# Two waits of GpSimd at tile 17 in an attention block with rotary embedding

## The chip, the cores and the metric

The kernel runs on eight cores of one Trainium2 chip, one image of the batch on each, with the same program and no exchange between them. The metric is the device time of one execution in microseconds, which is that of the slowest core.

## What is computed

Per image: 1024 tokens with 768 channels; twelve heads of 64. All in float32:

```python
h = group_norm(x, G=32)
q, k, v = split(h @ qkv_w + qkv_b)            # 12 heads of 64
q, k = rope(q), rope(k)                       # t * cos + rot_half(t) * sin
attn = softmax((q * 64 ** -0.5) @ k.T)
y = x + (attn @ v) @ proj_w + proj_b
```

## The kernel before

Channels lie on partitions, tokens along the row. The heads are taken two at a time: pairs 0 to 5. A pair has four units (two heads, two halves of 512 queries), and a unit has eight tiles of 128 keys by 512 queries, so each pair has tiles 0 to 31. Every engine goes through the same loop over pairs and tiles with an order written out by hand in tables; the engines meet through counting semaphores only. While pair p is attended, the projections and the rotary embedding of pair e = p + 1 are made in between, in pairs 0 to 4.

Precision is kept by splitting each operand of a matmul in a high part rounded to fp32r and a low part, the rest.

What each engine does for tile i of pair p:

- TensorE: the scores of tile i + 2 into one of three PSUM banks `st` (L1063, L1064), which waits for the low part of p of the tile three earlier; then jobs of the bank `by` (maxima L1106, the row of the maxima L1112, sums of a unit L1116 and L1117), some matmuls of the next pair's projections into `bx` (L1001), and the two value products `u1` (L1076, from p_hi) and `u2` (L1082, from p_lo). At the first tile of a unit, `u1` waits for VectorE's L842 and `u2` for L844.
- ScalarE: the exponential of tile i + 2 twice, rounded into one of eight slots `p_hi` (L616) and in full back to `st` (L617). Besides: the row of maxima into `qb` (L654), evacuations of projections (L630), the rounding of `q_hi` and `k_hi` (L641; k at tile 20), the rounded sum `sum_hi` (L682), and at the end of a unit the copies L672 and L675.
- VectorE: `p_lo` (L809) of tile i + 2, the maxima (L830, L837 ends a group), the low part of the weights (L798), the adds of the turned q and k (`rope_add`, L815; both halves of k at tile 19, after p_lo), the low parts of q and k (`qk_lo`, L819; k at tile 20), and at a unit's start the adds L842 and L844.
- GpSimd: it sums `p_hi` of a unit over tiles (`add_up`: L525 for the first four tiles, L530, and L538, the fold of two accumulators), takes `sum_lo` from the fold (`split_sum`, L543, at tiles 1, 9, 17 and 25 for the unit before), multiplies q and k and their turned copies by cos and sin (`rope`: L510, L511; k at tile 14) and normalises a head's output (`normalise`, L554).
- SyncE issues every DMA, in its own order. `rotate` turns raw q and k by copies to `rot`; `spread` copies the high and low parts of q and k to the operands `qa`, `qb`, `ka`, `kb` of both heads.

The waits that tie GpSimd's adds to ScalarE: ScalarE may write a slot of `p_hi` only when GpSimd has added the tile that lay in it eight tiles before,

```python
act.wait_ge(pv_done, n - KT + 1)
act.wait_ge(acc_done, (unit - 1) * 3 + max(k // 2, 1))
```

with k the number of the tile in its unit. For the first four tiles of a unit this is the unit before's L525. `add_done["k"]` counts VectorE's k adds (two for each pair), `qklo_done["k"]` its k low parts (one for each), starting with pair 0's own, made before the loop.

At tile 17 GpSimd issues `split_sum` of the unit of tiles 8 to 15, and then `add_up` for tile 18, which is the L525 of the unit of tiles 16 to 23.

Of the kernel before, what the change touches and what calls it, by code (L numbers as in the profile page):

```python
# [20 lines left out]
HALVES = N // Q  # L21
# [155 lines left out]
def build(nc, xT, wqkv, bqkv, ropeT, wp, bp, out):  # L177
# [12 lines left out]
    with ExitStack() as ctx:  # L190
# [6 lines left out]
        def sem(name):  # L197
            return ctx.enter_context(nc.semaphore(name))
# [103 lines left out]
        add_done = {o: sem(f"add_{o}_done") for o in "qk"}  # L302
        qkhi_done = {o: sem(f"{o}hi_done") for o in "qk"}
        qklo_done = {o: sem(f"{o}lo_done") for o in "qk"}
# [174 lines left out]
        def _(pool):  # L479
# [26 lines left out]
            def rope(e, o, half):  # L506

                cut = slice(half * Q, half * Q + Q)
                pool.wait_ge(rot_load[o][half], e * 64 + 64)
                g.tensor_tensor(raw[o][:, cut], raw[o][:, cut], cos2[:, cut], ALU.mult).then_inc(mul_raw_done[o], 1)  # L510
                g.tensor_tensor(rot[:, cut], rot[:, cut], sin2[:, cut], ALU.mult).then_inc(mul_rot_done[o], 1)  # L511

            def add_up(p, i):

                unit, r = p * UNITS + i // KT, i % KT // 2
                if r == 0:
                    return

                pool.wait_ge(hi_done, p * TILES + i + 2)
                if r == 1:  # L520
                    if unit:

                        pool.wait_ge(fold_done, unit)
                    for j in range(2):
                        m = g.tensor_tensor(acc[:, j], p_hi[:, j], p_hi[:, 2 + j], ALU.add)  # L525
                    m.then_inc(acc_done, 1)
                else:
                    pool.wait_ge(acc_done, unit * 3 + r - 1)
                    for j in range(2):
                        m = g.tensor_tensor(acc[:, j], acc[:, j], p_hi[:, 2 * r + j], ALU.add)  # L530
                    m.then_inc(acc_done, 1)
                if r == 3:
                    pool.wait_ge(acc_done, unit * 3 + 3)
                    if unit:

                        bank, n_before = y_bank(("sum", unit - 1))
                        pool.wait_ge(y_done[bank], n_before + 1)
                    g.tensor_tensor(acc_sum[:], acc[:, 0], acc[:, 1], ALU.add).then_inc(fold_done, 1)  # L538

            def split_sum(unit):  # L540

                pool.wait_ge(sumhi_done, unit + 1)
                g.tensor_tensor(sum_lo[:], acc_sum[:], sum_hi[:], ALU.subtract).then_inc(sumlo_done, 1)  # L543

            def normalise(unit):
                n, _, cut = sum_chain(unit)
                part = slice(unit // 2 % 2 * D, unit // 2 % 2 * D + D)

                pool.wait_ge(rb_load, n * 16 + 16)
                pool.wait_ge(u_free, unit + 1)  # L550
                for j in range(cut.stop // Q):
                    cols_j = slice(j * Q, j * Q + Q)
                    out_att = att[part, unit // UNITS, cols_j]
                    m = g.tensor_tensor(out_att, out_att, recip_b[part, cols_j], ALU.mult)  # L554
                m.then_inc(att_done, 1)
                if part.start:

                    pool.wait_ge(att_done, n + 1)
# [4 lines left out]
            for p in range(PAIRS):  # L563
                e, nxt = p + 1, p < LAST
                for i in range(TILES):
                    if i % KT == 1 and p * UNITS + i // KT:
                        split_sum(p * UNITS + i // KT - 1)
                    if p == LAST and i in GIVE_WAY:

                        pool.wait_ge(attlo_done, 2 * GIVE_WAY[i])  # L570
                    if i % 2 and i + 1 < TILES and p * UNITS + (i + 1) // KT < LAST_UNIT:
                        add_up(p, i + 1)
                    if p == LAST:
                        for t in WP_SPLIT.get(i, ()):
                            pool.wait_ge(wphi_done, t + 1)
                            g.tensor_tensor(xn_lo[:, t * C:t * C + C], wp_raw[t % len(wp_raw)], xn_hi[:, t * C:t * C + C],
                                            ALU.subtract).then_inc(wplo_done, 1)
                    if nxt:
                        for job in ROPE.get(i, ()):
                            rope(e, *job)  # L580
                    if i in NORMALISE and p * UNITS + NORMALISE[i] > 0:
                        if NORMALISE[i] < 0:

                            pool.wait_ge(fold_done, p * UNITS + 3)
                        normalise(p * UNITS + NORMALISE[i])
# [6 lines left out]
        def _(act):  # L592
# [57 lines left out]
            def minus_max_row(job):  # L650
                _, e, h, half = job
                bank, n_before = y_bank(job)
                act.wait_ge(y_done[bank], n_before + 1)
                a.copy(qb[h][D:D + 1, half * Q:half * Q + Q], by[D:D + 1, bank]).then_inc(y_free[bank], 1)  # L654
# [131 lines left out]
        def _(dve):  # L786
# [77 lines left out]
            def out_part(job):  # L864
                c, half, _, _ = job
                dve.wait_ge(x_done, X_AT["out", *job] + 1)
                r = res[c][:, half * Q:half * Q + Q]
                dve.wait_ge(res_load[c], 16)
                v.scalar_tensor_tensor(r, bx[:], bias_p[:, c:c + 1], r, ALU.add, ALU.add).then_inc(x_free, 1)
# [56 lines left out]
            for p in range(PAIRS):  # L926
                e, nxt, turned_v = p + 1, p < LAST, transposes(p)
                splits = SPLIT_W if p else FIRST_SPLIT_W
                for i in range(TILES):
# [20 lines left out]
                    if p == LAST:  # L950
                        for t in ATT_SPLIT.get(i, ()):
                            if t == 2:

                                for h in range(2):
                                    for o in "qk":
                                        dve.wait_ge(set_load[h][o], PAIRS * SET[o])
                            att_low(t)
                        for job, _, end in OUT_PLAN[i]:
                            if end == 3 * (job[3] - job[2]):
                                out_part(job)  # L960
# [292 lines left out]
```

## Time and profile before

| | us |
|---|---|
| median of 3 runs | 525.33 (525.23 to 526.61) |
| the profiled execution | 525.46 |
| its span from first to last instruction, core 0 (the slowest) | 523.7 |
| spans of cores 1 to 7 | 521.6, 522.5, 522.3, 522.6, 522.0, 521.6, 521.3 |
| granted TensorE clock, cores 0 to 7 | 0.993 to 1.000 |
| busy on core 0: TensorE matmuls, VectorE, ScalarE, GpSimd | 475.9, 415.4, 348.9, 361.4 |

The execution is longer than the span by 1.8 us, which lies around the first and the last instruction. Busy time does not hold the time in which an engine only waits for a semaphore.

### The profile page before, as it was taken

How to read it: one execution, taken by the hardware profiler on the slowest of the kernel's cores; microseconds unless marked ns; L12 is line 12 of the kernel's file. 1: busy time of each engine (PE TensorE's matmuls, PEld its weight loads, DVE VectorE, ACT ScalarE, POOL GpSimd, SP SyncE). 2: the span in 40 equal slices, each digit the busy share in tenths (PEclk: the TensorE clock that was granted, in tenths of full speed). 3: DMA queues.
4: the chain of work that ended last, by engine and by line, in shares of the span. 5: the costliest groups of instructions: out<-in, count | busy, mean ns of one | idle time of the engine just before them, and what ended most of it. 6: DMA issues, size and time to landing. Idle time of an engine off the chain costs nothing.

```text
span 523.7 us, 7024 instructions; the slowest of 8 cores (521.3 to 523.7 us)
## 1 busy us (share of the span) xinstructions
PE 475.9 (91%) x2086; PEld 368.4 (70%) x2086; DVE 415.4 (79%) x625; ACT 348.9 (67%) x606; POOL 361.4 (69%) x271
## 2 busy tenths in 40 slices
PE   0399999998999999999899999999999866999997
PEld 0288578665787777887678877778877644878785
DVE  4666478998887978879787889897798799674765
ACT  0341368878787688868777787878778885554630
POOL 5100038997759898878998599996989997635610
PEclk9999999999999999999999999999999999999999
DMA  8725820331621433413506224252245456100006
GB/s 196 216 55 133 191 75 31 74 69 41 152 68 33 121 82 79 100 45 92 121 22 152 72 70 104 60 122 80 55 88 123 127 134 201 62 1 1 21 12 240
DMA packets 24229, 48.72 MB, mean 93 GB/s; under 512 B 9344, under 2 KB 9344, under 8 KB 24192
## 3 DMA queue, kind: packets, MB, share of 16 engines
q1 hardware_dynamic: 24192, 48.28, 36.1%
q8 instruction: 17, 0.28, 0.2%
q14 instruction: 20, 0.16, 0.1%
HBM read 19.80 MB, written 3.19 MB: 44 GB/s over the span
## 4 chain that ended last, share of the span: by engine, by line
PE 64%; DVE 13%; issue 8%; ACT 8%; DMA 3%; POOL 2%; SPq 1%; ACTq 0%; DVEq 0%; POOLq 0%
PE bx L1001 15%; PE bx L1019 7%; PE by L1106 6%; PE u L1082 6%; PE st L1063 6%; PE st L1064 5%; PE u L1076 5%; PE st L1001 4%; DVE maxes L830 4%; DVE p_lo L809 3%; DMA att<-xT 2%; ACT st L617 2%; DVE raw_k L815 2%; PE st L1019 2%; PE by L1112 2%
## 5 line engine op out<-in xcount | busy, mean ns | idle before, releaser
L616 ACT ACTIVATE p_hi<-st 128x512 fp32r<-128x512 f32 x192 | 115.0, 599 | 78.9 <-PE st L1064 77.4
L809 DVE TENSOR_TENSOR p_lo<-st,p_hi 128x512 fp32r<-128x512 f32 x192 | 130.5, 683 | 22.1 <-ACT st L617 21.3
L830 DVE TENSOR_REDUCE maxes<-by 128x1 f32<-128x512 f32 x192 | 124.6, 682 | 23.8 <-PE by L1106 23.6
L530 POOL TENSOR_TENSOR acc<-acc,p_hi 128x512 f32<-128x512 f32 x92 | 127.1, 1403 | 20.2 <-ACT p_hi L616 14.9
L617 ACT ACTIVATE st<-st 128x512 f32<-128x512 f32 x192 | 114.4, 596 | 0.0
L525 POOL TENSOR_TENSOR acc<-p_hi 128x512 f32<-128x512 f32 x46 | 63.0, 1391 | 50.4 <-ACT p_hi L616 49.1
L1082 PE MATMUL u<-p_lo,vs 128*128 128x512 f32 x192 | 77.6, 404 | 6.3 <-DVE p_lo L809 4.7
L1076 PE MATMUL u<-p_hi,vs 128*128 128x512 f32 x192 | 77.2, 402 | 1.5 <-issue 1.4
L1063 PE MATMUL st<-qa,ka 128*128 128x512 f32 x192 | 75.8, 395 | 2.7 <-ACT qb L654 2.7
L1064 PE MATMUL st<-qb,kb 128*128 128x512 f32 x192 | 75.3, 392 | 0.0
L1106 PE MATMUL by<-ka,qa 128*128 128x512 f32 x184 | 64.7, 404 | 6.5 <-DVE maxes L830 5.9
L1001 PE MATMUL bx<-xn_hi,w_hi 128*128 128x512 f32 x174 | 68.5, 394 | 0.2 <-DVE w_lo L798 0.2
L1001 PE MATMUL bx<-xn_lo,w_hi 128*128 128x512 f32 x174 | 68.3, 392 | 0.0
L1001 PE MATMUL bx<-xn_hi,w_lo 128*128 128x512 f32 x174 | 68.2, 392 | 0.0
L1082 PEld LDWEIGHTS u<-p_lo,vs 128*128 128x128 f32 x192 | 36.3, 189 | 20.0 <-DVE p_lo L809 9.5
L1106 PEld LDWEIGHTS by<-ka,qa 128*128 128x128 f32 x184 | 34.5, 187 | 22.0 <-DVE maxes L830 14.5
L543 POOL TENSOR_TENSOR sum_lo<-acc_sum,sum_hi 128x512 fp32r<-128x512 f32 x23 | 30.7, 1333 | 21.3 <-ACT sum_hi L682 21.0
L1063 PEld LDWEIGHTS st<-qa,ka 128*128 128x128 f32 x192 | 36.1, 188 | 11.9 <-issue 4.9
L1076 PEld LDWEIGHTS u<-p_hi,vs 128*128 128x128 f32 x192 | 36.1, 188 | 9.6 <-issue 3.5
L1064 PEld LDWEIGHTS st<-qb,kb 128*128 128x128 f32 x192 | 36.1, 188 | 8.0
L1001 PEld LDWEIGHTS bx<-xn_hi,w_hi 128*128 128x128 f32 x174 | 32.7, 188 | 8.5 <-ACT raw_k L630 0.7
L1001 PEld LDWEIGHTS bx<-xn_hi,w_lo 128*128 128x128 f32 x174 | 32.7, 188 | 7.2
(211 smaller groups left out, 797.7 us busy)
## 6 DMA issues: line engine op xcount, KB each, us to landing
w_raw<-wqkv SPq DMA_DIRECT2D x16, 384.0 KB, 3.3
ka<-k_hi SPq DMA_DIRECT2D x24, 256.0 KB, 4.6
att<-xT SPq DMA_DIRECT2D x6, 512.0 KB, 10.5
rot<-raw_q SPq DMA_DIRECT2D x48, 64.0 KB, 2.0
qa<-q_hi SPq DMA_DIRECT2D x12, 256.0 KB, 3.0
qb<-q_hi SPq DMA_DIRECT2D x12, 256.0 KB, 3.7
qa<-raw_q SPq DMA_DIRECT2D x12, 256.0 KB, 4.3
kb<-raw_k SPq DMA_DIRECT2D x12, 256.0 KB, 4.4
```

The lines of the kernel that those rows point to most:

```text
L525: m = g.tensor_tensor(acc[:, j], p_hi[:, j], p_hi[:, 2 + j], ALU.add)
L530: m = g.tensor_tensor(acc[:, j], acc[:, j], p_hi[:, 2 * r + j], ALU.add)
L616: a.activation(p_hi[:, k], st[:, n % ST], ACT.Exp, scale=SCALE).then_inc(hi_done, 1)
L617: a.activation(st[:, n % ST], st[:, n % ST], ACT.Exp, scale=SCALE).then_inc(exp_done, 1)
L809: v.tensor_tensor(p_lo[:, n % (KT // 2)], st[:, n % ST], p_hi[:, i % KT], ALU.subtract).then_inc(lo_done, 1)
L830: v.tensor_reduce(maxes[:, i // 2, i % 2:i % 2 + 1], by[:, bank], AX.X, ALU.max, negate=True).then_inc(y_free[bank], 1)
L1001: return t_.matmul(bank, wt[:, t * P:t * P + P], xt[:, t * N + half * Q:t * N + half * Q + Q], start=i == 0, stop=i == PROD - 1)
L1063: t_.matmul(st[:, n % ST], ka[h][:, key], qa[h][:, qs], start=True, stop=False)
L1064: t_.matmul(st[:, n % ST], kb[h][:, key], qb[h][:, qs], start=False, stop=True).then_inc(st_done, 1)
L1076: t_.matmul(u1[:], vs[h][:, k, 0:2 * D], p_hi[:, k], start=k == 0, stop=k == KT - 1)
L1082: t_.matmul(u2[:], vs[h][:, k, D:3 * D], p_lo[:, n % (KT // 2)], start=k == 0, stop=k == KT - 1).then_inc(pv_done, 1)
L1106: m = t_.matmul(by[:, bank], queries[:, qt * P:qt * P + P], keys[:, kh * Q:kh * Q + Q], start=True, stop=True)
```

## The change

GpSimd gets two waits at tile 17 of the pairs 0 to 4. The first is ahead of `split_sum` and is for both of VectorE's adds of the turned k of the next pair; the second is behind `split_sum` and ahead of `add_up`, and is for the low part of that k. No work is added, removed or moved.

```diff
@@ -563,8 +563,14 @@
             for p in range(PAIRS):
                 e, nxt = p + 1, p < LAST
                 for i in range(TILES):
+                    if nxt and i == 17:
+
+                        pool.wait_ge(add_done["k"], HALVES * (e + 1))
                     if i % KT == 1 and p * UNITS + i // KT:
                         split_sum(p * UNITS + i // KT - 1)
+                    if nxt and i == 17:
+
+                        pool.wait_ge(qklo_done["k"], e + 1)
                     if p == LAST and i in GIVE_WAY:
 
                         pool.wait_ge(attlo_done, 2 * GIVE_WAY[i])
```

## Rows read from the trace of the kernel before

**Rows 1.** The page's first part, core 0: busy us, share, instructions.

```profile
PE 475.9 (91%) x2086; PEld 368.4 (70%) x2086; DVE 415.4 (79%) x625; ACT 348.9 (67%) x606; POOL 361.4 (69%) x271
```

**Rows 2.** Waits of core 0, whole span: us in total, times, longest.

```profile
PE u L1082 <- DVE p_lo L809: 4.7, 6, 1.7
```

**Rows 3.** Timeline of TensorE, core 0: start, us, instruction, [idle before it and its releaser].

```profile
119.96 0.50 PE L1082 MATMUL u<-p_lo,vs 128*128 128x512 f32 x1 [0.20 <-DVE att L844]
...
258.20 0.50 PE L1082 MATMUL u<-p_lo,vs 128*128 128x512 f32 x1 [1.65 <-DVE p_lo L809]
...
398.12 0.50 PE L1082 MATMUL u<-p_lo,vs 128*128 128x512 f32 x1 [0.45 <-DVE p_lo L809]
...
402.14 0.39 PE L1082 MATMUL u<-p_lo,vs 128*128 128x512 f32 x1
```

**Rows 4.** Timeline of VectorE, core 0, pair 4.

```profile
391.57 2.41 DVE L815 TENSOR_TENSOR raw_k<-raw_k,rot 128x512 f32<-128x512 f32 x2
...
395.10 2.37 DVE L819 TENSOR_TENSOR raw_k<-raw_k,k_hi 128x1024 fp32r<-128x1024 f32 x1 [0.52 <-ACT k_hi L641]
...
400.72 0.68 DVE L844 TENSOR_TENSOR att<-u,t 64x512 f32<-64x512 f32 x1
...
410.26 0.16 DVE L837 TENSOR_REDUCE neg_m<-maxes 128x4 fp32r<-128x8 f32 x1
```

**Rows 5.** Instructions on raw_k, core 0: ns min/median/max, first and last start.

```profile
L815 DVE TENSOR_TENSOR raw_k<-raw_k,rot x10: 681/1705/1779, 110.2 to 392.2; 128x512 f32<-128x512 f32 x10
...
L819 DVE TENSOR_TENSOR raw_k<-raw_k,k_hi x6: 1215/1797/2373, 58.8 to 395.1; 128x1024 fp32r<-128x1024 f32 x6
```

**Rows 6.** Timeline of GpSimd, core 0, pair 4.

```profile
391.68 1.75 POOL L543 TENSOR_TENSOR sum_lo<-acc_sum,sum_hi 128x512 fp32r<-128x512 f32 x1
393.39 3.00 POOL L525 TENSOR_TENSOR acc<-p_hi 128x512 f32<-128x512 f32 x2
396.53 6.02 POOL L530 TENSOR_TENSOR acc<-acc,p_hi 128x512 f32<-128x512 f32 x4
```

**Rows 7.** Timeline of ScalarE, core 0, pair 4.

```profile
392.57 0.58 ACT L654 CAST qb<-by 1x512 fp32r<-1x512 f32 x1 [1.35 <-PE by L1112]
394.01 1.06 ACT L641 CAST k_hi<-raw_k 128x1024 fp32r<-128x1024 f32 x1 [0.86 <-DVE raw_k L815]
...
396.67 0.60 ACT L616 ACTIVATE p_hi<-st 128x512 fp32r<-128x512 f32 x1
...
404.03 0.61 ACT L682 CAST sum_hi<-acc_sum 128x512 fp32r<-128x512 f32 x1
```

**Rows 8.** Timelines of VectorE and ScalarE, core 0, pairs 0, 1 and 2.

```profile
110.23 2.83 DVE L815 TENSOR_TENSOR raw_k<-raw_k,rot 128x512 f32<-128x512 f32 x2
...
115.19 0.59 ACT L616 ACTIVATE p_hi<-st 128x512 fp32r<-128x512 f32 x1
...
179.62 3.42 DVE L815 TENSOR_TENSOR raw_k<-raw_k,rot 128x512 f32<-128x512 f32 x2
...
185.73 0.60 ACT L616 ACTIVATE p_hi<-st 128x512 fp32r<-128x512 f32 x1
...
252.36 1.69 DVE L815 TENSOR_TENSOR raw_k<-raw_k,rot 128x512 f32<-128x512 f32 x1 [1.25 <-POOL rot L511]
...
256.74 0.59 ACT L616 ACTIVATE p_hi<-st 128x512 fp32r<-128x512 f32 x1
```

**Rows 9.** Timelines of VectorE, GpSimd and ScalarE, core 3, pair 4.

```profile
390.11 2.45 DVE L815 TENSOR_TENSOR raw_k<-raw_k,rot 128x512 f32<-128x512 f32 x2
...
391.97 4.08 POOL L525 TENSOR_TENSOR acc<-p_hi 128x512 f32<-128x512 f32 x2
...
393.67 1.22 DVE L819 TENSOR_TENSOR raw_k<-raw_k,k_hi 128x1024 fp32r<-128x1024 f32 x1 [0.52 <-ACT k_hi L641]
...
396.17 0.60 ACT L616 ACTIVATE p_hi<-st 128x512 fp32r<-128x512 f32 x1 [0.82 <-POOL acc L525]
...
409.22 0.16 DVE L837 TENSOR_REDUCE neg_m<-maxes 128x4 fp32r<-128x8 f32 x1
```

## The prediction, made blind

> **What bounds the kernel now.** I first read the page's busy shares: TensorE carries matmuls for 91% of the span [rows 1]. So outside the start and the tail an edit counts only by what it does to TensorE's idle time, or by what it adds to a chain that TensorE waits for. Then I read who waits for whom: TensorE's second matmul of a value product (L1082) waits in all 4.7 us for VectorE's low part of p, in six places [rows 2]. In each of the pairs 0 to 4 one of the six lies just after the work on k, about tile 23: the largest is 1.65 us in pair 2, in pair 4 it is 0.45 [rows 3]. The rest I read from the timelines of that place, first of pair 4 engine by engine, then of the other pairs, then of the other cores.
>
> Pair 4 shows the pattern. VectorE reaches the two adds of the turned k at 391.57 and takes 2.41 us for both; the low part of k takes 2.37 us [rows 4]. The same instructions elsewhere take as little as 681 ns for one add and 1215 ns for the low part [rows 5]. At the same time GpSimd runs its own adds: it starts sum_lo at 391.68, the first two adds of the new unit (L525) at 393.39, and they end at 396.39 [rows 6]. Both engines work on SBUF and both get slower: the L525 pair takes 3.00 us here against the 2.53 us that I read in pair 0, where VectorE has no such add beside it.
>
> The other reader of that L525 pair is ScalarE. The exponential of tile 24 (L616) overwrites p_hi slot 0, so it waits for the first count of acc_done of the unit of tiles 16 to 23, which is this L525 pair. In pair 4 it starts at 396.67, 0.28 us after GpSimd is through [rows 6, 7]. This is the number on which I put most weight: GpSimd has almost no time to spare there.
>
> **The change, part by part.** Two waits and no instruction of work are added, in pairs 0 to 4. GpSimd holds in front of sum_lo until both k adds are done, and in front of L525 until k's low part is done. What stands behind it on GpSimd: sum_lo (read by TensorE's sum job at tile 23), the L525 pair (ScalarE's tile 24), the L530s (tiles 28 and 30), the fold L538 (ScalarE's sum_hi at tile 25) and the next normalisation. No DMA is issued from GpSimd, and no instruction of SyncE's queue is moved; its copies of k_hi and k's low part can only start earlier.
>
> *What VectorE gains.* Let A be the start of the adds, 391.57 in pair 4. With GpSimd still they take 2 x 0.68 = 1.3 us instead of 2.41 [rows 4, 5]. ScalarE's cast k_hi must follow its qb copy, which began at 392.57 [rows 7] and takes some 0.6, so the cast starts at A + 1.6 instead of A + 2.44, takes 1.06 and ends at A + 2.66. The low part then takes 1.22 instead of 2.37, and is done at A + 3.9 (395.5) instead of 397.47. So VectorE gets its next p_lo to TensorE 2 us earlier, and the stall at tile 23 goes. If that were all, each pair would gain its stall.
>
> *What GpSimd loses.* sum_lo runs from A + 1.4 to A + 2.7, while ScalarE casts. In pair 0 the cast would be ready sooner, but the low part then meets sum_lo still running and would end at about A + 2.7 + 1.2, the same A + 3.9. Then GpSimd is released, at A + 4.0 with a tenth for the semaphore. The L525 pair takes 2.53 undisturbed and ends at A + 6.5, and tile 24's exponential starts at A + 6.6. Bounds: with no meeting at all A + 6.35, with one more collision of half a microsecond A + 7.0. I take A + 6.6. Against it the exponential starts now at:
> pair 0: 115.19 with A = 110.23, so A + 4.96, and 1.64 later by the change [rows 8]
> pair 1: 185.73 with A = 179.62, A + 6.11, 0.5 later [rows 8]
> pair 2: 256.74; there only the second add (from 252.36) is behind GpSimd, whose L511 it waited for, so the release is worked out from it: adds done 253.05, sum_lo to 254.4, low part to 255.6, L525 to 258.2, exponential 258.3, which is 1.56 later [rows 8]
> pair 3 as pair 4; pair 4: A + 5.10, 1.5 later [rows 4, 7]; in pair 3 I found A + 5.22, 1.4 later.
> So the wait does not vanish, it moves: from TensorE waiting for p_lo at tile 23 to ScalarE waiting for GpSimd at tile 24.
>
> *Who pays for it.* Behind tile 24's exponential on ScalarE come tile 25's, the row copy and the copies that close the unit, then VectorE's two adds (L842, L844), then TensorE's first value product of the next unit. In pair 0 TensorE already waits at its end, 0.20 us for L844 at 119.96 [rows 3]: no slack, all of 1.64 is paid. In pair 1 it waits the same 0.20: the 0.5 is paid. In pairs 2 to 4 that chain has room: in pair 4 TensorE takes the product at 402.14 [rows 3], 0.74 after L844 ended at 401.40 [rows 4].
>
> How much room there is up to the next pair is shown by the trace itself. On core 3 in pair 4 the low part of k happened to take 1.22 us, the L525 pair 4.08, and tile 24's exponential waited 0.82 us for it: this is nearly what the change asks for everywhere [rows 9]. From the start of the adds to that exponential core 3 takes 6.06 us and core 0 5.10: 0.96 later. From the start of the adds to the end of the maxima (L837, which gates the next pair's first scores) core 3 takes 19.11 and core 0 18.69: 0.42 later [rows 4, 7, 9]. So a delay d of the exponential costs about d - 0.55 in pairs 2 to 4, though the p_lo stall at tile 23 was gone on core 3. That difference holds both the gain and the loss.
>
> *The sum on core 0:* 1.64 + 0.5 + (1.56 - 0.55) + (1.4 - 0.55) + (1.5 - 0.55) = 4.95 us later. Behind the L525 pair GpSimd meets VectorE less, four L530s take 5.2 us where they now take 6.02 [rows 6], so the fold is done at about 404.8, when the equally shifted sum_hi cast (404.03 now [rows 7]) asks for it: nothing more is paid. The end of the program moves with it, since between the places TensorE and VectorE are full. From the profiled execution, 525.46 us with a span of 523.7, this gives 530.4; the median shown, 525.33, is 0.13 below it, so **530.2 us**. Other cores have the usual pattern in pair 1 too (about 0.9 instead of 0.5), but start 1.1 us or more below core 0.
>
> *A rule on the lock.* VectorE's add of two SBUF operands is stretched beside GpSimd's adds, from 0.68 to as much as 1.78 us [rows 4 to 6]. By the Trainium skill (SBUF — State Buffer, Who interferes with whom) a VectorE instruction with two SBUF inputs contends with a GpSimd instruction that reads SBUF, and the loser blocks for the whole instruction. By that rule the lock costs what it is held for and no more; a wait that also covers ScalarE's cast holds GpSimd for time in which no one has the lock, which speaks against this change. The trace agrees on the size: 2.37 - 1.22 = 1.15 us of blocking is less than one GpSimd add.
>
> **Rivals.**
> 1. *Tile 24 does not wait, and the stalls are won (faster).* Place: ScalarE's exponential of tile 24. If GpSimd were released by A + 2.5 in pairs 2 to 4 it would meet its time, and all p_lo stalls after k would go: the five hold 3.6 of the 4.7 us [rows 2], and each restart costs TensorE some 0.15 more (0.50 for its first matmul instead of 0.39, and a gap ahead of it), so 4.3 us less, 521.0 us. For it: pair 0's exponential now has 4.4 us to spare. Against it: the cast alone ends at A + 2.66, and the other pairs have 0.28 us.
> 2. *Gain and loss cancel (same).* If the release came at A + 3.0, with the exponential at A + 5.6, pairs 2 to 4 would hide it in their 0.55 us, pair 1 would gain its 0.5, and pair 0 would pay 0.6: 525.5 us. Against it: the wait is on the end of the low part, and core 3's row.
> 3. *The delay is paid in full, without the 0.55.* GpSimd stays late into the fold and the normalisation, and VectorE's maxima (tiles 25 to 28) start later by the whole delay: 1.64 + 0.5 + 1.56 + 1.4 + 1.5 = 6.6, and 532 us. Against it: it regains some 0.8 us of its lag on the L530s.
>
> **How the numbers follow.** A measurement of this kernel can tell about 0.3% (1.6 us) from no change. My forecast has 0.76, rival 1 0.06, rival 2 0.06, rival 3 0.12. The forecast's own range follows from the exponential at A + 6.35 or A + 7.0 in five places (-1.3, +2.0) with 0.2 us of room more or less in three: 528.3 to 532. With rival 3 inside and rivals 1 and 2 outside it holds 8 in 10 and some more for unequal cores: 527.4 to 532.2. Faster 0.06, same 0.06, slower 0.88.
>
> **What would show each step.** In the profile after: k adds at 0.68 us each and k's low part at about 1.22 in all five pairs (VectorE's step); k_hi 0.8 to 1.5 us earlier behind A; sum_lo at A + 1.4, L525 at A + 4.0 (GpSimd's step); a wait of ScalarE's p_hi for POOL's acc L525 in five places, of about 2 us each, which now has no row on this core (the moved wait); no wait of L1082 for p_lo after k; and L842/L844 ending the wait of TensorE at tile 24 in all five pairs. If k's low part still took 2.37, GpSimd would be held longer and the time above the range. If the exponential of tile 24 started before A + 5.6, I would be wrong in sign.

## The result, and the profile after

The changed kernel takes 533.47 us (531.75 to 533.72, 4 runs), the one before 525.97 (4 runs): a ratio of 1.0143 (95% interval 1.0128 to 1.0159). It is slower, as forecast, but by 7.5 us instead of 4.9, and it lies 1.3 us above the range. The ratios here and below leave out the few executions in which the cores of one die ran longer at a lower clock; the medians hold them.

First the cores of the profiled execution (533.65 us), with span and mean granted clock:

```profile
core 0: 525.6 us, clock 0.994
...
core 3: 530.6 us, clock 0.987
...
core 7: 531.9 us, clock 0.981
```

Before, core 0 was the slowest with 523.7 and core 7 the fastest with 521.3. Core 0 has become 1.9 us longer, core 7 10.6 us. Part of this is where the cores stood before the first wait: core 0 reaches the k adds of pair 0 at 107.04 instead of 110.23, core 7 at 109.26 instead of 109.51. From there to the end core 0 has become 5.1 us longer and core 7 10.8, and the clock goes with it. The page, now of core 7, shows work that hardly changed: against the page before (of core 0: 475.9, 415.4, 348.9, 361.4) VectorE has lost 10 us of busy time and GpSimd 8, as they block each other less, and TensorE has 7 us more, as matmuls take longer at the lower clock [rows 1]. On core 0 itself VectorE has 8.9 us less, GpSimd 7.5 less and TensorE 1.5 more.

```profile
PE 483.3 (91%) x2086; PEld 374.6 (70%) x2086; DVE 405.4 (76%) x625; ACT 349.7 (66%) x606; POOL 353.6 (66%) x271
```

The waits of core 7 (us in total, times, longest) show the two new waits (the second and third row) and the one that they make, which core 0 of before didn't have (the first):

```profile
ACT p_hi L622 <- POOL acc L525: 12.4, 5, 3.0
...
POOL sum_lo L543 <- DVE raw_k L821: 9.4, 5, 4.5
...
POOL acc L525 <- DVE raw_k L825: 6.0, 5, 1.3
```

The place itself, pair 4 of core 0 (timelines of VectorE, GpSimd, ScalarE and TensorE), against [rows 3, 4, 6, 7]:

```profile
392.76 1.38 DVE L821 TENSOR_TENSOR raw_k<-raw_k,rot 128x512 f32<-128x512 f32 x2
395.43 1.23 DVE L825 TENSOR_TENSOR raw_k<-raw_k,k_hi 128x1024 fp32r<-128x1024 f32 x1 [0.69 <-ACT k_hi L647]
412.48 0.16 DVE L843 TENSOR_REDUCE neg_m<-maxes 128x4 fp32r<-128x8 f32 x1
...
394.22 1.29 POOL L543 TENSOR_TENSOR sum_lo<-acc_sum,sum_hi 128x512 fp32r<-128x512 f32 x1 [1.23 <-DVE raw_k L821]
396.74 2.54 POOL L525 TENSOR_TENSOR acc<-p_hi 128x512 f32<-128x512 f32 x2 [1.23 <-DVE raw_k L825]
...
394.35 1.05 ACT L647 CAST k_hi<-raw_k 128x1024 fp32r<-128x1024 f32 x1
399.39 0.60 ACT L622 ACTIVATE p_hi<-st 128x512 fp32r<-128x512 f32 x1 [2.28 <-POOL acc L525]
...
403.51 0.47 PE L1082 MATMUL u<-p_hi,vs 128*128 128x512 f32 x1 [0.98 <-issue]
404.18 0.50 PE L1088 MATMUL u<-p_lo,vs 128*128 128x512 f32 x1 [0.20 <-DVE att L850]
```

With A = 392.76 the cast starts at A + 1.59 (forecast 1.6), k's low part ends at A + 3.90 (3.9), L525 starts at A + 3.98 (4.0) and ends at A + 6.52 (6.5), and tile 24's exponential starts at A + 6.63 (6.6). TensorE's wait for p_lo at tile 23 is gone, and it waits at the unit's start instead.

What was not forecast is in pair 0. There TensorE has few projections at tile 24, and all its idle time now lies in one piece. Before, it lay in two (core 0):

```profile
116.06 0.50 PE L1082 MATMUL u<-p_lo,vs 128*128 128x512 f32 x1 [0.64 <-DVE p_lo L809]
...
119.29 0.47 PE L1076 MATMUL u<-p_hi,vs 128*128 128x512 f32 x1 [0.87 <-issue]
```

After, on core 7:

```profile
119.85 0.77 PE L1082 MATMUL u<-p_hi,vs 128*128 128x512 f32 x1 [3.31 <-DVE t L848]
```

and the stretches around it (us, then busy time of PE, PEld, DVE, ACT, POOL, then the granted clock, DMA share and GB/s):

```profile
118.00:120.00 2.00, 0.15 (x1) 0.18 (x1) 1.45 (x3) 1.93 (x4) 1.50 (x3) 0.81 0.03 5
120.00:122.00 2.00, 2.00 (x5) 1.30 (x6) 1.44 (x4) 1.34 (x3) 1.92 (x3) 0.50 0.02 1
122.00:124.00 2.00, 2.00 (x6) 1.61 (x5) 1.36 (x3) 1.61 (x3) 0.70 (x2) 0.50 0.04 2
124.00:126.00 2.00, 2.00 (x6) 1.52 (x6) 1.32 (x3) 1.09 (x2) 2.00 (x2) 0.50 0.32 104
126.00:128.00 2.00, 2.00 (x10) 1.63 (x9) 2.00 (x4) 1.09 (x2) 1.86 (x3) 0.98 0.07 27
```

After 3.31 us without a matmul the granted clock is 0.50, the lower level of 1.2 GHz, and in 2 us TensorE issues 5 or 6 matmuls where it issues 10 at the upper one. Before, the same stretches of core 7 stand at 1.00 throughout:

```profile
120.00:122.00 2.00, 2.00 (x9) 1.31 (x9) 1.97 (x6) 1.83 (x5) 0.04 (x1) 1.00 0.04 2
122.00:124.00 2.00, 1.90 (x8) 1.21 (x9) 2.00 (x4) 1.57 (x4) 2.00 (x2) 1.00 0.31 117
```

By the Trainium skill (TensorE: Matmul & The Clock Gate, Part 1) the low rate is the default, and activity releases it. The trace agrees, with 0.50 behind the idle time.

How much this costs can be read as the time from the first k add (A) to the maxima, that is to the start of the instruction that closes those of tiles 25 to 28 (L837, after: L843), in us, pairs 0 to 4, from the timelines:

| | pair 0 | 1 | 2 | 3 | 4 | sum |
|---|---|---|---|---|---|---|
| before, core 0 | 17.66 | 19.20 | 19.92 | 18.81 | 18.69 | 94.3 |
| after, core 0 | 20.85 | 19.76 | 19.72 | 19.68 | 19.72 | 99.7 |
| before, core 7 | 17.68 | 18.69 | 19.18 | 18.81 | 18.68 | 93.0 |
| after, core 7 | 20.92 | 19.74 | 22.19 | 19.86 | 20.34 | 103.1 |

In pair 0 tile 24's exponential comes 1.52 us later and the maxima 3.2: the other 1.7 is the clock's. On core 7 the same happens in pair 2: TensorE idles 1.88 us ahead of the value product, the clock stands at 0.50 from 267 to 269, and the maxima come 3.0 us later though the exponential does by 1.93 only. In pair 5, the last, it falls between 416 and 432, which it does on six of the eight cores in both kernels, and once more, here on core 7:

```profile
448.00:450.00 2.00, 0.16 (x2) 0.02 (x1) 2.00 (x5) 2.00 (x4) 0.08 (x1) 1.00 0.60 244
450.00:452.00 2.00, 2.00 (x6) 1.59 (x7) 1.97 (x4) 0.51 (x1) 2.00 (x2) 0.59 0.00 0
452.00:454.00 2.00, 2.00 (x7) 1.59 (x6) 0.43 (x1) 0.00 (x0) 1.53 (x1) 0.56 0.00 0
```

This fall at about 450 is on five of the eight cores after, and on one (about 442) before. It makes the step from one L843 (before: L837) to the next 25.6 us long instead of 24.0. But the 1.8 us of idle time in front of it are there on every core of both kernels, so why it falls more often after is open. The one before it has no price that can be seen: the step that holds it takes 18.0 to 18.1 us after, with it or without. Pair 0's is on all eight cores after and on none before. A last, small part: in pair 4 of core 7 VectorE's sums of the columns, ahead of the maxima, waited for their DMA, the extra 0.6 us of that pair:

```profile
410.32 0.17 DVE L857 TENSOR_REDUCE col_sums<-cols 128x8 f32<-128x16 f32 x1 [0.85 <-DMA cols<-t]
```

### The profile page after: what moved, and what is told of

It is laid out like the page before. It is cut to its first block, busy times and chain, and to the rows that moved or that the text cites. A ratio compares the mean times of both kernels' runs of the same rounds, so it can differ in the third digit from the quotient of the medians.

```text
span 531.9 us, 7029 instructions; the slowest of 8 cores (525.6 to 531.9 us)
## 1 busy us (share of the span) xinstructions
PE 483.3 (91%) x2086; PEld 374.6 (70%) x2086; DVE 405.4 (76%) x625; ACT 349.7 (66%) x606; POOL 353.6 (66%) x271
## 4 chain that ended last, share of the span: by engine, by line
PE 64%; DVE 12%; ACT 8%; issue 6%; POOL 4%; DMA 4%; SPq 1%; ACTq 0%; DVEq 0%; POOLq 0%
PE bx L1007 14%; PE by L1112 7%; PE bx L1025 7%; PE u L1088 6%; PE st L1069 6%; PE u L1082 6%; PE st L1070 6%; PE st L1007 4%; POOL acc L525 3%; DVE maxes L836 3%; DMA att<-xT 2%; ACT st L623 2%; PE by L1118 2%; PE st L1025 2%; PE u L1007 2%
## 5 line engine op out<-in xcount | busy, mean ns | idle before, releaser
L836 DVE TENSOR_REDUCE maxes<-by 128x1 f32<-128x512 f32 x192 | 124.5, 682 | 27.7 <-PE by L1112 27.4
L530 POOL TENSOR_TENSOR acc<-acc,p_hi 128x512 f32<-128x512 f32 x92 | 122.4, 1352 | 20.5 <-ACT p_hi L622 14.8
L525 POOL TENSOR_TENSOR acc<-p_hi 128x512 f32<-128x512 f32 x46 | 60.7, 1342 | 55.1 <-ACT p_hi L622 48.5
L1082 PE MATMUL u<-p_hi,vs 128*128 128x512 f32 x192 | 79.0, 412 | 8.9 <-issue 5.5
L1088 PE MATMUL u<-p_lo,vs 128*128 128x512 f32 x192 | 79.0, 411 | 2.9 <-DVE att L850 1.7
L1069 PE MATMUL st<-qa,ka 128*128 128x512 f32 x192 | 77.2, 402 | 2.6 <-ACT qb L660 2.6
L1070 PE MATMUL st<-qb,kb 128*128 128x512 f32 x192 | 76.6, 399 | 0.0
L1112 PE MATMUL by<-ka,qa 128*128 128x512 f32 x184 | 66.2, 417 | 4.0 <-DVE maxes L836 3.7
L1112 PEld LDWEIGHTS by<-ka,qa 128*128 128x128 f32 x184 | 36.0, 196 | 19.4 <-DVE maxes L836 11.1
```

Source lines behind the costliest of these rows:

```text
L836: v.tensor_reduce(maxes[:, i // 2, i % 2:i % 2 + 1], by[:, bank], AX.X, ALU.max, negate=True).then_inc(y_free[bank], 1)
L1069: t_.matmul(st[:, n % ST], ka[h][:, key], qa[h][:, qs], start=True, stop=False)
L1070: t_.matmul(st[:, n % ST], kb[h][:, key], qb[h][:, qs], start=False, stop=True).then_inc(st_done, 1)
L1082: t_.matmul(u1[:], vs[h][:, k, 0:2 * D], p_hi[:, k], start=k == 0, stop=k == KT - 1)
L1088: t_.matmul(u2[:], vs[h][:, k, D:3 * D], p_lo[:, n % (KT // 2)], start=k == 0, stop=k == KT - 1).then_inc(pv_done, 1)
L1112: m = t_.matmul(by[:, bank], queries[:, qt * P:qt * P + P], keys[:, kh * Q:kh * Q + Q], start=True, stop=True)
```

## The experiments

Every ratio is that to the kernel before, run on the same chip beside it, with its 95% interval. The letter A is always the start of the k adds in the pair.

### Which pairs pay

```diff
-                    if nxt and i == 17:
+                    if p == 0 and i == 17:
```

(both waits; the other kernel has `nxt and p and i == 17`)

> Both waits in pair 0 only. Theory (held L525 plus clock): in pair 0 the exponential of tile 24 waits for GpSimd, TensorE idles about 3.3 us in one piece ahead of the first value product of tile 24, and its granted clock falls to the lower level behind that gap on every core. From the adds of k in pair 0 to the next end of the maxima 2.4 to 3.2 us more than before; pairs 1 to 4 as before. Time 2 to 4 us above before. Rival (the waits cost a fixed amount for each pair, 7.5 us in 5 places): 1.5 us above before.

> Both waits in pairs 1 to 4 only. Theory: no lower clock about 120 us; each of the pairs pays its delay of tile 24's exponential less its room, 0.5 to 1.0 us, and where the clock falls again after a gap, more: 3 to 5 us above before. Rival (nearly all of the loss is pair 0's gap and its clock): within 1 us of before. Together with the kernel that has them in pair 0 alone it should make the 7.5 us of the change.

Pair 0 alone: 528.59 us, ratio 1.0052 (1.0037 to 1.0067). Pairs 1 to 4 alone: 530.64 us, 1.0089 (1.0070 to 1.0107). Together that is 1.41%, the whole of the change. With the waits in pair 0 alone the fall about 120 us is on all eight cores and the maxima of pair 0 come 2.4 to 3.4 us later; with those in pairs 1 to 4 alone no core has it. The fall about 265 us is on six cores of that kernel, behind 1.55 to 2.2 us of idle time, and on one of the changed kernel's profile. After such an idle time it comes or doesn't, from core to core.

### One wait at a time

> Only the first wait, for the adds of k, in pairs 0 to 4. The adds run at 0.68 us. sum_lo at A + 1.4, L525 from A + 2.7. Theory (all is decided by the end of L525 against tile 24's exponential): L525 meets k's low part, which starts about A + 2.7, and ends at A + 5.3 to 6.4, so tile 24 starts 0.2 to 1.3 us later than before in pairs 1 to 4 and up to 1.4 in pair 0: 0 to 4 us above before, less than half of the change's loss. Rival (the hold of sum_lo is what costs, through TensorE's sum job at tile 23): the full 7.5 us, with TensorE waiting for sum_lo.

```diff
                         split_sum(p * UNITS + i // KT - 1)
-                    if nxt and i == 17:
-
-                        pool.wait_ge(qklo_done["k"], e + 1)
```

531.15 us, 1.0107 (1.0088 to 1.0125). With the first wait alone two thirds to three quarters of the loss are there, and the fall about 120 us is on all eight cores. I had put it below a half. Pair 4 of core 1:

```profile
394.29 1.37 DVE L818 TENSOR_TENSOR raw_k<-raw_k,rot 128x512 f32<-128x512 f32 x2
396.98 1.22 DVE L822 TENSOR_TENSOR raw_k<-raw_k,k_hi 128x1024 fp32r<-128x1024 f32 x1 [0.72 <-ACT k_hi L644]
...
397.00 3.61 POOL L525 TENSOR_TENSOR acc<-p_hi 128x512 f32<-128x512 f32 x2
...
400.73 0.60 ACT L619 ACTIVATE p_hi<-st 128x512 fp32r<-128x512 f32 x1 [2.06 <-PE u L1085]
```

sum_lo, which is held, is followed by L525, and this starts just as k's low part does. It takes 3.61 us instead of 2.54 and ends at A + 6.32. Tile 24's exponential starts at A + 6.44, 0.2 us ahead of the changed kernel: the same delay by another road. (The profile puts the wait down to TensorE's L1085, which has an instruction that ends at 400.62. But ScalarE needs only the one of tile 16, eight tiles before, and that lies ahead of the adds; L525's end at 400.61 is what fits.)

> Only the second wait, for the low part of k, in pairs 0 to 4, behind sum_lo. The second add of k still meets sum_lo in pairs 2 to 4. Theory (L525 held to the end of the low part decides): low part done at about A + 3.9 to 4.3, L525 ends at A + 6.5 to 6.9, so nearly the whole loss of the change, 6 to 8 us above before, with the drop in pair 0. Rival (the first wait costs as much as the second): 3 to 4 us above before.

```diff
-                    if nxt and i == 17:
-
-                        pool.wait_ge(add_done["k"], HALVES * (e + 1))
                     if i % KT == 1 and p * UNITS + i // KT:
```

538.21 us, 1.0254 (1.0236 to 1.0272): worse than both waits together, which neither theory had. Pair 4 of core 1:

```profile
403.05 2.46 DVE L818 TENSOR_TENSOR raw_k<-raw_k,rot 128x512 f32<-128x512 f32 x2
406.63 1.23 DVE L822 TENSOR_TENSOR raw_k<-raw_k,k_hi 128x1024 fp32r<-128x1024 f32 x1 [0.52 <-ACT k_hi L644]
...
407.94 2.54 POOL L525 TENSOR_TENSOR acc<-p_hi 128x512 f32<-128x512 f32 x2 [2.98 <-DVE raw_k L822]
...
414.71 0.47 PE L1079 MATMUL u<-p_hi,vs 128*128 128x512 f32 x1 [1.88 <-issue]
```

sum_lo meets the k adds, which take 2.46 us, and k's low part, which L525 is held for, ends at A + 4.81, 0.9 us later. The exponential comes at A + 7.55, TensorE idles 1.88 us, and the clock falls behind it in each of the five pairs on this core. So 0.9 us more of delay in pairs 1 to 4 costs 4.7 us, more than their sum, and the rest is the clock's. Given the second wait, the first one is a gain.

### The order on GpSimd

> The first wait stays at tile 17; the second is moved behind L525, ahead of the L530 of tile 20. Theory: L525 runs from A + 2.7 and meets k's low part; whichever is first, L525 ends by A + 5.3 to 6.5, as with the first wait alone, and holding L530 costs nothing more, as its reader is tile 28: within 1 us of the kernel with the first wait alone, and at least 3 us below the changed kernel. Rival (holding GpSimd anywhere until the low part costs the same): as the changed kernel.

```diff
-                    if nxt and i == 17:
+                    if nxt and i == 19:
                         pool.wait_ge(qklo_done["k"], e + 1)
```

532.64 us, 1.0131 (1.0111 to 1.0150). L525 again runs from A + 2.7 to A + 6.2 against k's low part, and the exponential starts at A + 6.3, as with the first wait alone; on that the expectation holds. It is 1 us below the changed kernel, not 3, and the intervals can't tell it from the kernel with the first wait alone. The traces can: the five stretches from A to L843 make 98.9 us in the mean of the eight cores, against 98.7 with the first wait alone and 100.8 in the changed kernel's second profile. So the held L530 costs nothing there that can be seen.

> The adds L525 for tile 18 are issued ahead of both waits; then the wait for the adds of k, sum_lo, and the wait for k's low part ahead of the L530 of tile 20. Theory (what costs is the held L525): no wait of ScalarE's p_hi for L525, tile 24's exponential at A + 5.1 or sooner; the k adds may still meet L525, k's low part mostly runs alone at 1.2 to 1.4 us, so the wait for p_lo at tile 23 shrinks; no clock drop in pair 0; time 0 to 4 us below before. Rival (any hold of GpSimd there costs, since all its later sums and the fold come late): 3 us or more above before.

```diff
                     if i % KT == 1 and p * UNITS + i // KT:
+                        if nxt and i == 17:
+                            add_up(p, i + 1)
+                            pool.wait_ge(add_done["k"], HALVES * (e + 1))
                         split_sum(p * UNITS + i // KT - 1)
+                        if nxt and i == 17:
+                            pool.wait_ge(qklo_done["k"], e + 1)
...
-                    if i % 2 and i + 1 < TILES and ...:
+                    if i % 2 and not (nxt and i == 17) and i + 1 < TILES and ...:
```

525.06 us, 0.9990 (0.9978 to 1.0003): both waits are there, in all pairs, and the whole loss is gone. This is the test of the main theory. No row of ScalarE's p_hi waiting for L525 is left. In pair 4 of core 4 the exponential starts at A + 5.14, as before. That k's low part would mostly run alone is missed: in pairs 1 to 4 sum_lo, late now, meets it.

```profile
386.51 2.45 DVE L820 TENSOR_TENSOR raw_k<-raw_k,rot 128x512 f32<-128x512 f32 x2
390.09 2.38 DVE L824 TENSOR_TENSOR raw_k<-raw_k,k_hi 128x1024 fp32r<-128x1024 f32 x1 [0.52 <-ACT k_hi L646]
...
386.68 3.45 POOL L525 TENSOR_TENSOR acc<-p_hi 128x512 f32<-128x512 f32 x2
390.08 1.30 POOL L543 TENSOR_TENSOR sum_lo<-acc_sum,sum_hi 128x512 fp32r<-128x512 f32 x1
...
391.65 0.60 ACT L621 ACTIVATE p_hi<-st 128x512 fp32r<-128x512 f32 x1
```

In pair 0 it is otherwise. There the stretch from A to the maxima takes 16.2 us on seven cores and 16.6 on one, against 17.7 before: a gain of 1.4 us. What takes it back, as far as these traces show, is the fall in pair 5 (here about 440): it is on seven of the eight cores, against one before, and costs 1.6 us where it comes. So the kernel is level with the one before by a gain and a loss, and not because the waits do nothing.

> L525 for tile 18 first, then one wait, for k's low part, then sum_lo. k's low part now meets no instruction of GpSimd and takes 1.2 us in all pairs, done at about A + 4.8 in pairs 1 to 4 (the adds still meet L525); sum_lo ends at A + 6.2. Theory: TensorE's sum job at tile 23 asks for it at A + 5.5, so TensorE waits 0.5 to 0.8 us there instead of for p_lo: within 1.5 us of before, either way. Rival (the low part's 1.2 us is a gain as such): 2 us or more below before.

(the first wait of the kernel above becomes `qklo_done["k"], e + 1`, the second is dropped)

528.00 us, 1.0045 (1.0032 to 1.0058). k's low part takes 1.23 us, and TensorE waits for sum_lo in all five pairs, 5.4 us in all (1.1 each time; I had put 0.5 to 0.8, and the time within 1.5 us of before):

```profile
PE by L1119 <- POOL sum_lo L543: 5.4, 5, 2.0
```

The low part is done at A + 4.8, 1.1 us sooner than before, and the kernel is 2.4 us slower by the ratio: the short low part is no gain as such.

> As the kernel with sum_lo last, and TensorE's sum job of that unit is issued at tile 24 instead of 23 in pairs 0 to 4, so that it doesn't ask early. Theory: the waits for p_lo at tile 23 are gone, no new wait of tile 24's exponential, no wait for sum_lo: 2 to 4 us below before. Rival (the gain at tile 23 is taken back at the unit's start, where ScalarE's chain through tile 24's exponential is next, with 0.7 us of room): 0.5 us below to 1 us above before.

(the kernel above, and this)

```diff
+    plan = Y_PLAN[i]
+    if pair < LAST:
+        plan = [] if i == 23 else [("sum", 1)] if i == 24 else plan
-    for j in Y_PLAN[i]:
+    for j in plan:
```

532.00 us, 1.0120 (1.0105 to 1.0134). The second value product of tile 24 comes 0.6 us sooner (A + 10.0 in pair 4 of core 1, from 10.6), and yet the maxima end at A + 19.7 instead of 18.7, with a new wait of TensorE's maxima for a bank of `by` (L1112 for L836, 0.91 us in pair 1). So the gain at tile 23 is taken back, and both theories are missed: the kernel is 6.3 us slower than the one before. The clock has a part in it: in pair 0 TensorE idles 2.0 us in one piece on all eight cores, and on five of them the clock falls behind it, about 122 us. That the sum job in front of the maxima keeps the bank is my reading; it was not tested.

### The clock by itself

> The changed kernel itself, again, beside the others of this call on one chip: 1.3 to 1.6% above before. Its spans and clocks by core are the base for the next one.

533.54 us, 1.0161 (1.0142 to 1.0179): the change repeats. In this profile the fall about 120 us is on all eight cores again, that about 265 on four and that about 450 on five.

> The changed kernel with 12 more score-like matmuls of 512 columns (2.8 us) on TensorE in pair 0, tile 24, just ahead of the first value product, into a bank that is overwritten next; nothing reads them. Theory (the clock falls because TensorE had been idle for over 3 us): the idle time there shrinks to some 0.5 us, the granted clock stays at the upper level about 120 us on every core, and the time is 0.5 to 2 us below the changed kernel although work was added. Rival (the clock falls for another reason, or costs nothing there as VectorE is the limit): the drop stays, or the time is the same within 0.3 us or longer.

```diff
                     if i % KT == 0:
+                        if (p, i) == (0, 24):
+                            bank, n_before = y_bank(("max", 1, 0, 0, 0))
+                            pe.wait_ge(y_free[bank], n_before)
+                            for _ in range(12):
+                                t_.matmul(by[:, bank], qa[1][:, 0:P], ka[1][:, 0:Q], start=True, stop=True)
                         values(p, i)
```

530.99 us, 1.0118 (1.0097 to 1.0139), 2.5 us below the changed kernel on the same chip (I had put 0.5 to 2), with 2.88 us of matmuls added. TensorE idles 0.59 us there, the exponential still starts at A + 6.5, and the granted clock stays up (core 1):

```profile
118.00:120.00 2.00, 1.36 (x5) 0.57 (x4) 1.45 (x3) 1.93 (x5) 1.59 (x2) 1.00 0.05 6
120.00:122.00 2.00, 1.85 (x8) 1.57 (x9) 1.65 (x6) 1.83 (x4) 1.92 (x2) 1.00 0.01 0
122.00:124.00 2.00, 1.99 (x10) 1.18 (x8) 2.00 (x5) 1.84 (x4) 1.27 (x2) 1.00 0.04 2
```

No core has the fall about 120. From A to the maxima pair 0 now takes 19.20 us, which is the 17.67 of before and the exponential's 1.52.

> The changed kernel with matmuls that nothing reads ahead of the first value product of tile 24: 12 in pair 0, and 4 (0.9 us) in each of pairs 1 to 4. Theory (delay of the exponential 4.8 us, the rest the clock's): no drop about 120 and none about 265 us; what falls in pair 5 may stay; 4.5 to 6 us above before. Rival (the clock has no part; it is all held work): 7 us or more above before.

(`nxt and i == 24`, the bank of pair p + 1, and `range(4 if p else 12)`)

530.44 us, 1.0092 (1.0077 to 1.0106). No core has a fall about 120 or 265; five still have one or two in pair 5. The change without these falls costs 4.8 us (4.0 to 5.6).

### A version that beats the one before

> Pair 0 alone: L525 for tile 18 first, then the wait for the adds of k, sum_lo, the wait for k's low part; pairs 1 to 4 as in the kernel before. In pair 0 GpSimd had passed L525 before the adds anyway, so only the L530s are held: the adds of k run at 0.68 us, tile 24's exponential starts at A + 3.4 instead of A + 4.96, no clock fall at 120 us, and the next end of the maxima comes 1.4 us sooner behind the adds. Theory (this is paid out to the end): 0.5 to 1.5 us below before. Rival (a gain in pair 0 is lost to waits in pair 1 or to the clock in pair 5): within 0.3 us of before.

(the kernel with L525 first, with `p == 0 and i == 17` in place of `nxt and i == 17`)

525.06 us against 526.11, 0.9974 (0.9957 to 0.9991): 1.4 us faster, by the interval 0.5 to 2.3. The reason is in the profile of the kernel with L525 first in all pairs. In pair 0 GpSimd had passed L525 before the adds began; what is held is only the L530s, which nobody needs soon. There tile 24's exponential starts at A + 3.4 instead of A + 4.96. The one execution of this last kernel with a profile took 2608 us and tells nothing of the usual one. So that its pair 0 does the same, and that the fall in pair 5 comes less often than with the waits in all pairs, is not shown.

## Why the prediction was wrong

- **Direction and mechanism: right.** GpSimd had 0.28 us to spare at tile 24, the hold is longer, and the wait moves to ScalarE's exponential. Shown by the wait's own row (12.4 us in five places) and by the kernel with L525 first, where it and all the loss vanish.
- **The timing of the step: right.** A + 6.63 against A + 6.6 in pair 4, 6.65 in pair 3; 6.67 in pair 1; 6.48 in pair 0. The fold was done at A + 13.23, as forecast, and ScalarE's sum_hi did not wait for it.
- **"A delay d of the exponential costs d - 0.55": right in pairs 3 and 4.** On core 0 delays of 1.43 and 1.53 us cost 0.87 and 1.03. In pair 1 a delay of 0.56 cost 0.56, as forecast. In pair 2 of cores 1, 3 and 5 delays of 1.62, 2.22 and 2.31 cost 1.12, 1.71 and 1.82. What core 3 had done once by chance was a good measure of what the change does each time.
- **Pair 2 on core 0: wrong in size.** I had 1.0 us and it was -0.2. Before, the second add had come late there (done at A + 3.62, behind GpSimd's L511) and after it did not (done at A + 1.48), so the exponential was late by 0.36 instead of 1.56. Less the room of 0.55 that is the -0.2: the rule held, its input didn't.
- **The step that failed: "nothing more is paid" in the sum on core 0, and with it "The end of the program moves with it".** The sum treats TensorE's idle time as time and no more. But pair 0 already had 0.87 + 0.20 us idle at the unit's start, I added 1.64, and the 0.64 of the stall at tile 23 moved there too; from there the clock falls to its lower level on every core, 0.9 to 1.7 us more. On core 7 it falls again in pair 2, 1.6 us beyond the delay less its room, and on five cores in pair 5, 1.6 us each time (against one before; why, is open). Filling the idle time of pair 0 gave back 2.5 us.
- **"Other cores ... start 1.1 us or more below core 0": a bad reason to leave them out.** The falls differ from core to core, and the slowest core sets the time. Over the four executions and eight cores of the changed kernel the mean span is 529.2 us against 522.2 in the profile before, so +7.0, and the slowest lies 2.2 above its mean instead of 1.5. A core's span rises 0.56 us for each microsecond of span times (1 - clock), a fit on 32 points, and the mean of that went from 2.5 to 6.3: some 2.1 us. A count of the falls in the two profiles gives the same, in the mean of eight cores: 1.1 us in pair 0, 0.2 in pair 2 and 0.8 in pair 5. That leaves 4.9 us for the held work, near the forecast's 4.95 and the 4.8 of the filled kernel. The agreement is in part luck. On core 0 pair 2 was too high and pair 0's clock missing: the held work cost 3.8 us there. On core 7, which sets the time, it cost 6.7, the late DMA of pair 4 included, and the clock 3.3 in pairs 0 and 2.
- **The range's upper end** doesn't follow from its own terms: 2.0 and three times 0.2 us above 530.2 are 532.8, not 532. The result lies above that too.
- **Rival 3** gave 532 and was nearer in number, but its reason is not what happened: pairs 2 to 4 paid about 0.5 us less than their delay.
- **The rule on the lock** that the prediction takes from the Trainium skill (SBUF — State Buffer, Who interferes with whom) fits the kernels here: k's low part takes 1.22 to 1.24 us with GpSimd still or starting just after it, 1.35 when it meets the tail of an instruction, and 2.3 to 2.4 when L525 or sum_lo is ahead of it, and in turn the L525 pair takes 3.0 to 3.6, and twice before 4.1, instead of 2.54 when it meets VectorE.

## What to carry to other kernels

Ahead of a wait put on an engine that "has time", look up who reads what is queued behind it, and how long before its end they ask: 0.28 us of room for a hold of 2 us decided this case, and the order (the instruction with the impatient reader first, then the wait) was worth 8 us. When a stall of TensorE moves or grows, add up all idle time that it joins; one piece of over 3 us cost more than its length here, as the lower clock behind it is paid too, and the slowest of eight cores was one that met it often. A price that a trace has paid once by chance on another core was a good estimate here: compare the cores before summing durations. And sum over every core, not over the one that was slowest before.

## What the runs showed of the hardware

- TensorE's granted clock fell to 0.50 (1.2 GHz) after 3.1 to 3.4 us without a matmul on all eight cores in each profile that had that gap. After gaps of 1.4 to 2.3 us it fell on some cores and not on others of the same kernel and execution: the changed kernel in pair 2, 1.88 us on core 7 with a fall, 2.24 on core 3 and 2.25 on core 5 without; the kernel with the low part's wait at tile 19, 1.42 us on core 2 with a fall, 2.00 and 2.04 on cores 1 and 3 without.
- What a fall costs depends on where it comes: 0.9 to 1.7 us in pair 0, 1.6 about 450 us, nothing that can be seen about 425.
- A wait that avoids one meeting of VectorE and GpSimd on SBUF makes another as easily: sum_lo or L525 is there when the low part comes. Over the whole span both engines together lost 16.4 us of busy time on core 0 and 17.1 on core 7, and the kernel became slower.
